# A decoder on eight cores: four static orders of work rewritten, and eight products of a constant tile ahead of the first tokens

### Which function is being tuned?

```python
x = x + _L0_attn_ref(_layernorm(x), ...)            # 8 heads, differential, layernorm, Wo
x = x + _L0_xattn_ref(_layernorm(x), ctx_1024, ...) # 3 rounds of slot attention with a GRU
x = x + _L0_ffn_ref(_layernorm(x), ...)             # 8 experts, top 2, squared relu, hidden 256
x = x + _L1_attn_ref(_layernorm(x), ...)            # causal, 8 heads of 128, one key and value head
x = x + _L1_xattn_ref(_layernorm(x), ctx_1024, ...) # 16 heads of 8, keys with strides 1, 2, 4, 8
x = x + _L1_ffn_ref(_layernorm(x), ...)             # softmax gates over 8 experts of 128x128
```

### Which lines change?

The four lists of `ORDER` are rewritten from the first letters to the last; each chain still takes the same steps in the same order. At its start VectorE fills `wvi` with ones. TensorE waits for that, and multiplies the tile with itself eight times into the PSUM bank `fused_psum[:, 0]`; nobody reads the result, and both places are written anew later. Only then TensorE waits for the first weights.

```diff
--- before.py
+++ after.py
@@ -94,6 +94,7 @@
 }
 
 
+IDLE_PRODUCTS = 8
 EARLY = {"c_ident": 128, "vectors": NV, "L0_attn_Wq": 128, "L0_attn_Wk": 128, "L0_attn_Wv": 128, "L0_attn_bv": 128,
          "c_hmask": 4, "lambdas": 4 * HD0}
 FUSED = {"L0_xattn_Wk": 128, "L0_xattn_Wq": 128, "L0_xattn_Wv": 128, "L0_attn_Wo": 128, "L0_xattn_gru_wih": 384}
@@ -105,29 +106,29 @@
 
 ORDER = {
     "pe": (
-        "aaawabbaabddccabcbbacacbcabdabcdaacbcddabcacbbcdacbddcbaadcbdadcdbbdaabddcccabbaaaddadccbaabbabcddbc"
...
-        "acbddcadbbcbcabaddadcdbacbbdcbddaadacbbdbdbdccdcaabbaabddacdaccbccbdbbcddbdbdd"
+        "aaabbabaabwccbbacaadcbdacbcabdadacbdbadcacabdbcddcbaadcbdacbdcdcaacdbbbdadaccaacbbaddaabdcacbbbabcdd"
...
+        "ddaadccacbcbbddadbdcacadaddbcdbbacabadcddccdcbbabaaaccddacdbabbcbcdccbdddbccdd"
     ),
     "act": (
-        "waababcaacdbbabcaacdwcbwwaabcbaccaddbdbcbcdcbawddcwwddbdaadcabbaadaaaccbbbcddabcbbacdcacbddbcdddaacb"
...
-        "bdacbdaccdbcabaadacdbcbbdbcddcdabbdbadbddcacbadbacdcbcdbdbd"
+        "waabbacaacbabbaadccdbwabacbawadcddbcwdbabdcbcwcdcdcaadbddawwcaabbaadbaccbababcddbbccadccbcddbaaddcdb"
...
+        "dcdabadaccbbabddaccadadbddccbbbdacdcdacdcbabacdcbdcabdcdbcd"
     ),
     "pool": (
-        "abcadaabcbbccdddabacabdcbacdadbbccddabcdabcdacaacacdbcacbddddbbbadbacacbadccbdbdacbdaaaaccccbbddbbdd"
+        "abacbdacbccbdadadabacbdbcaacdbdbccddabcdabcadaababacdcbbbacccddbddcadbacbdabcdcdabcdaaaabbccddbbccdd"
     ),
     "dve": (
-        "aawawwwabbbcwbcdcdadcwwawdwaabbcbbacccbdaadwawcwdbdbccbcaaaaadawbdbdabababdacwcbacwccbbacbdbdadbcdcd"
...
-        "bbdcdbdcdcacccdcccccacbababababbbbdbdbdabdbdcdadadadadddcccbccbbbcbdcbcccdddbdbdbbbddddd"
+        "aawawabwbbwbadadcccbwacbadwbwdbwcaccwcaadabwdbbddawbaaaacaccwdcddabababadbbabwccacccabbcbdbadwdbdwdc"
...
+        "dcdbcbcbadbbbcbdababbbabacdccddccdcccdcccdcbaddaddddacbaababbcdccbcdddbdcbdbcbcbccddddcd"
     ),
 }
 
@@ -360,6 +361,7 @@
         early_loaded, fused_loaded, late_loaded = sem("early_loaded"), sem("fused_loaded"), sem("late_loaded")
 
         set_vec = sem("set_vec")
+        idle_tile_set = sem("idle_tile_set")
         VALUES_SET, LNB_SET, ALL_SET = 6, 7, 8
         set_pe = sem("set_pe")
         set_act = sem("set_act")
@@ -404,6 +406,9 @@
         def _(pe):
             mm, tp = nc.tensor.matmul, nc.tensor.transpose
 
+            pe.wait_ge(idle_tile_set, 1)
+            for _ in range(IDLE_PRODUCTS):
+                mm(fused_psum[:, 0, 0:384], wvi[:, 0:128], wvi[:], start=True, stop=True)
             pe.wait_ge(early_loaded, 16)
 
             def programs(ch):
@@ -1283,6 +1288,7 @@
                     yield
                     dve.wait_ge(self.sem, value)
 
+            v.memset(wvi[:], 1.0).then_inc(idle_tile_set, 1)
             v.memset(mhalf[:], -0.5).then_inc(set_vec, 1)
             for ch in chains:
                 v.memset(ch.vaug[:], 1.0)
```

More of the change, by code:

```diff
@@ L107 @@
     "pe": (
-        "aaawabbaabddccabcbbacacbcabdabcdaacbcddabcacbbcdacbddcbaadcbdadcdbbdaabddcccabbaaaddadccbaabbabcddbc"
-        "ccadbbacdddabccdbaddacacbadbdcbabcdbcccadbaddcdabbacadacbadbcdbbacbdccacdbaddcdababcdacaabdcbdbcabcc"
-        "dcbaadadcddaabaccaacdccaccaccaccddacbbadbbbdbddadaddaddbbdddbdbbdaaabbdddababbbabaadbaadcaadacaadada"
-        "caaaccccaddbbaddbaabdbccddbdcaccbbccbbccaccbbccbccbccbbadcdacabccabddcaabcdabcbdccdcdabdccbcdcababbd"
-        "acbddcadbbcbcabaddadcdbacbbdcbddaadacbbdbdbdccdcaabbaabddacdaccbccbdbbcddbdbdd"
+        "aaabbabaabwccbbacaadcbdacbcabdadacbdbadcacabdbcddcbaadcbdacbdcdcaacdbbbdadaccaacbbaddaabdcacbbbabcdd"
@@ L113 @@
+        "acccbbdcddadccbadbadcdacbadbdcbbadbccadbaccdadbdabacadbabcbacdbdbcaaccbaccadaabadcbddabcdcbbaabbaadc"
+        "aabaacadcdbbcabdcbbdbacdaabbddaccaaacdbccacbcddabdcbddcbacbabcccaccacbdababbcaadcadacdadbbaddabddabb"
+        "adccbbacabccbddbbcdccdbabbcacbddaadcbbaccaddbcddbdabdcbdcbacabddaddbddcdbcbdcdbacadcdabcbadcbdbccadc"
+        "ddaadccacbcbbddadbdcacadaddbcdbbacabadcddccdcbbabaaaccddacdbabbcbcdccbdddbccdd"
     ),
     "act": (
-        "waababcaacdbbabcaacdwcbwwaabcbaccaddbdbcbcdcbawddcwwddbdaadcabbaadaaaccbbbcddabcbbacdcacbddbcdddaacb"
@@ L116 @@
-        "cadacadbbdabbccabccadcbdadbcdbdcabacadadcadbbdbbaccbaccadcdbadbdcdbcaacbdacadadbbdbccbcccabddaddadaa"
-        "caaacccacccaccaacccdbdbbbdbdddddddddbbbbbbbaaddaaaaaaabbacaddcabccbccbccbadcbdabccbddadcacbbcddcacba"
-        "bdacbdaccdbcabaadacdbcbbdbcddcdabbdbadbddcacbadbacdcbcdbdbd"
+        "waabbacaacbabbaadccdbwabacbawadcddbcwdbabdcbcwcdcdcaadbddawwcaabbaadbaccbababcddbbccadccbcddbaaddcdb"
+        "caadcdabbdbabcbacacdbdacbdcbaddabacdacabdcbbadcababcaccdbcaacbaabdacdbcdcbdbdbabcbaadaaadacdaccbdacb"
@@ L119 @@
+        "bcdabddabbbacddcbcbccbddcbccdcbccadcaddddddbddaabaaccaababdbbaabccdbbcabbcacadcddbdbcddbdccadadbcbca"
+        "dcdabadaccbbabddaccadadbddccbbbdacdcdacdcbabacdcbdcabdcdbcd"
     ),
     "pool": (
-        "abcadaabcbbccdddabacabdcbacdadbbccddabcdabcdacaacacdbcacbddddbbbadbacacbadccbdbdacbdaaaaccccbbddbbdd"
+        "abacbdacbccbdadadabacbdbcaacdbdbccddabcdabcadaababacdcbbbacccddbddcadbacbdabcdcdabcdaaaabbccddbbccdd"
     ),
     "dve": (
-        "aawawwwabbbcwbcdcdadcwwawdwaabbcbbacccbdaadwawcwdbdbccbcaaaaadawbdbdabababdacwcbacwccbbacbdbdadbcdcd"
@@ L125 @@
[L125 to L129, removed]
@@ L130 @@
-        "bbdcdbdcdcacccdcccccacbababababbbbdbdbdabdbdcdadadadadddcccbccbbbcbdcbcccdddbdbdbbbddddd"
+        "aawawabwbbwbadadcccbwacbadwbwdbwcaccwcaadabwdbbddawbaaaacaccwdcddabababadbbabwccacccabbcbdbadwdbdwdc"
+        "cdbcacbacaaabdcdddcdcdabdbbbaadcaaacccdbdddbbacbbbaccadacacddcbdabddbbbacbaaacadacdccbddbdbcabbdabaa"
+        "acabccbcccbabbaadaaacdbdcddcdcacaabcaabbabbabadadcadbadbdccbcbabcdacbbbbaabdcbaddaaddcdaabcccacccada"
+        "bbcbcaadacdaddaadadbcdcbadaabcbddaababadcadaacabcdadccbcccdbdbbbabbccabccdcacabdbbcbcbabbcababdabcac"
@@ L131 @@
+        "bccbcdcbadccdbccbddcbddcbbdacbdacdabdccaddbaddbdcddcddddcadabccadbbbdadaadbbddbdadabccbdccbbaaacbadd"
+        "ddcdcbdabbbbdcbcccdacaddbdbdcaccaccdbacdddbdaadcbcabdadbcadcdbadabacadadbccadabdcabacbabaadaacabadac"
+        "dcdbcbcbadbbbcbdababbbabacdccddccdcccdcccdcbaddaddddacbaababbcdccbcdddbdcbdbcbcbccddddcd"
     ),
```

### What did one profiled run look like?

How to read it: one execution, slowest core, us unless ns; L and a number is a source line. 1 busy time by engine, 2 the same in 40 slices (tenths; PEclk the granted TensorE clock), 3 DMA queues, 4 the chain that set the end, 5 groups by cost and what they waited for, 6 DMA issues and landing times.

```text
span 311.4 us, 5827 instructions; the slowest of 8 cores (307.0 to 311.4 us)
## 1 busy us (share of the span) xinstructions
PE 281.0 (90%) x1938; PEld 220.9 (71%) x1938; DVE 237.9 (76%) x930; ACT 194.4 (62%) x652; POOL 87.4 (28%) x120
## 2 busy tenths in 40 slices
PE   0699998899898988999999999999999998877994
PEld 0465454466896977899999997986799876545441
DVE  3865857867877777999745996975357698999985
ACT  1159998478889897586652115345779583654543
POOL 0455302465211011158342100201113123002344
PEclk9999999799999999999999999999999999999999
DMA  6993000000000000000000000000000000000001
GB/s 130 271 354 113 0 0 2 0 1 4 0 2 0 1 3 0 2 1 2 0 2 0 3 0 3 0 2 0 0 3 0 3 0 2 1 0 2 1 17 51
DMA packets 3941, 7.61 MB, mean 24 GB/s; under 512 B 447, under 2 KB 2555, under 8 KB 3784
## 3 DMA queue, kind: packets, MB, share of 16 engines
q1 hardware_dynamic: 3480, 6.15, 6.5%
q10 hardware_dynamic: 432, 1.10, 1.5%
HBM read 6.72 MB, written 0.52 MB: 23 GB/s over the span
## 4 chain that ended last, share of the span: by engine, by line
PE 66%; DVE 17%; ACT 9%; DMA 3%; issue 2%; POOL 2%; SPq 0%; DVEq 0%
PE PM L627 9%; PE PM L667 5%; PE PM L655 4%; PE PM L589 4%; PE PM L590 4%; PE PM L591 4%; PE PM L687 4%; PE PM L562 4%; DMA m_h<-in_x_dram 3%; PE PM L559 3%; PE PM L822 2%; PE PM L448 2%; ACT b_p L889 2%; PE PM L679 2%; DVE xn L1310 2%
## 5 line engine op out<-in xcount | busy, mean ns | idle before, releaser
L627 PE MATMUL PM<-wdn,m_h 128*128 128x128 f32 x256 | 31.1, 275 | 0.0
L627 PEld LDWEIGHTS PM<-wdn,m_h 128*128 128x128 f32 x256 | 30.0, 192 | 0.5 <-issue 0.5
L1030 ACT ACTIVATE b_p<-PM,b_nm 128x128 f32<-128x128 f32 x64 | 22.7, 379 | 12.2 <-DVE b_nm L1506 12.1
L1004 ACT ACTIVATE m_h<-PM 128x512 f32<-128x512 f32 x32 | 18.9, 597 | 9.6 <-PE PM L591 8.4
L1479 DVE SCALAR_TENSOR_TENSOR xc<-PM,m_w,xc 128x128 f32<-128x128 f32 x56 | 19.1, 346 | 6.0 <-PE PM L627 4.8
L1209 POOL TENSOR_TENSOR m_h<-m_h 128x512 f32<-128x512 f32 x16 | 17.8, 1124 | 16.4 <-ACT m_h L1004 16.4
L562 PEld LDWEIGHTS PM<-m_h 77*128 77x128 f32 x144 | 20.5, 191 | 1.4
L1219 POOL TENSOR_TENSOR b_p<-b_p,b_rs 128x512 f32<-128x512 f32 x8 | 8.3, 1040 | 47.0 <-DVE b_rs L1515 47.0
L562 PE MATMUL PM<-m_h 77*128 77x128 f32 x144 | 21.5, 276 | 0.0
L889 ACT ACTIVATE b_p<-PM,a_nm 128x128 f32<-128x128 f32 x64 | 18.8, 482 | 4.0 <-DVE a_nm L1346 4.0
L1506 DVE TENSOR_REDUCE b_nm<-PM 128x4 f32<-128x512 f32 x16 | 11.0, 689 | 11.1 <-PE PM L667 11.1
(11 more groups left out here) (295 smaller groups left out, 875.3 us busy)
## 6 DMA issues: line engine op xcount, KB each, us to landing
staging<-in_L_ffn_w_up_dram SPq DMA_DIRECT2D x2, 512.0 KB
wdn<-in_L_ffn_w_down_dram SPq DMA_DIRECT2D x1, 1024.0 KB
m_h<-in_x_dram SPq DMA_DIRECT2D x4, 128.0 KB, 9.4
staging<-in_L_attn_Wq_dram SPq DMA_DIRECT2D x1, 512.0 KB
wo<-in_L_attn_Wo_dram SPq DMA_DIRECT2D x1, 512.0 KB
fw<-in_L_ffn_expert_w_dram SPq DMA_DIRECT2D x1, 512.0 KB
out_dram<-xc SPq DMA_DIRECT2D x4, 128.0 KB, 1.7
b_p<-in_fused_dram ACTq DMA_DIRECT2D x1, 448.0 KB, 7.9
```

What stands on the lines that cost most here:

```text
L627: last = mm(ch.PB[:, f, (e % 4) * 128:(e % 4) * 128 + 128], ch.m_h[:, 2 * e + k, b * T:b * T + T], wdn[:, 2 * e + k, :], start=(k == 0), s ...
L1004: f(ch.m_hj[:, j, :], ch.PB[:, j % 2, :], ACT.Relu).then_inc(B["relu_r"].sem, 1)
L1030: last = f(ch.b_p[:, j, :], ch.PB[:, h, i * T:i * T + T], ACT.Exp, bias=ch.b_nm[:, j:j + 1], accum_out=ch.b_sum[:, j:j + 1])
```

### How long did it take before?

| what | value |
|---|---|
| time, median of 3 runs | 314.14 us (312.65 to 314.67) |
| span of the profiled execution, slowest core | 311.4 us (cores: 307.0 to 311.4) |
| TensorE busy | 281.0 us, 90% |
| VectorE busy | 237.9 us, 76% |
| ScalarE busy | 194.4 us, 62% |
| GpSimd busy | 87.4 us, 28% |
| chain that ended last | TensorE 66%, VectorE 17%, ScalarE 9%, DMA 3% |
| longest wait of TensorE | 10.2 us, for the first normalised tokens (line 419) |

### What happened to the run time?

New time over old: 0.9589, so faster.

The kernel after takes 301.79 us (median), the kernel before 314.61 us beside it: the ratio is 0.9589, with a 95% interval of 0.9555 to 0.9623. That is 12.8 us less, against 310.4 us forecast with a range down to 303.5 us. Runs in which the cores of one die show a lower granted clock (one of the five here, 341.96 us at 0.81 to 0.84) are left out of the comparisons.

The account below looks back on a forecast made before the run. The prediction took the time as TensorE's work plus its idle stretches: 314.1 us less 1.5 us for the products and 2.3 us for the lists gave 310.3 us. It predicted 310.4 us, range 303.5 to 316 us.

Parts of the forecast that it names:

- The step on the lists: After the start some 15 us of TensorE idle time; the new order, with work unchanged, takes out say 2.3 us.
- Products of the constant tile win 1.5 us: At the start, the faster pace shortens TensorE's first real products by 2.2 us, counted as 1.5 us at the kernel's end.
- They end near 7.3 us and delay nothing: Eight constant-tile products start near 1.3 us, take about 6 us and end before the first real product at 10.20 us.
- The full stretch: From 160 to 200 us TensorE has no idle time to give back.
- The way to the other side: One late operand stops all chains, 160 to 240 us opens 4 us of gaps, early gain nil: 316.5 us; slower by over 1%: 0.13.

### Why was the prediction wrong?

The direction was right, the size was not: 301.79 us measured, 310.4 us forecast, below the range. The terms of the forecast, 1.5 us for the products and 2.3 us for the lists, add up to 310.3 us.

**The main cause.** The rewritten lists bring the whole gain. With the new lists and without the products the kernel took 301.94 us (0.961 of the kernel before), with both parts 301.79 us, with the products alone 315.84 us (1.0054 of the kernel before).

**The step on the lists was mis-sized.** The forecast took some 15 us of TensorE's idle time after the start as what the order can win back, and counted 2.3 us of it, with no row that said how much. The new lists alone save 12.6 us. Two terms make up the saving, by the slowest cores of the two profiles. Time in the span without TensorE's work falls from 311.4 - 281.0 = 30.4 us to 300.3 - 277.5 = 22.8 us, by 7.6 us; of the 30.4 us, 10.2 us lie ahead of TensorE's first instruction, so 20.2 us could be won, not 15. In the stretch of 80 to 120 us alone TensorE is busy 38.53 us in place of 36.08 us. Its waits for VectorE at line 543 fall from 2.2 to 0.8 us, and those for ScalarE at line 778 from 2.2 to 0.6 us. And busy time itself falls by 3.5 us for the same 1938 instructions, which the forecast put at nothing, since it held the work for fixed. One part of that is the clock: in the kernel before, the mean granted clock is 0.95 in 40 to 60 us and 0.97 in 60 to 80 us, and with the new lists alone it is 1.00 in both. By these means 3.2 us were at the lower level of 1.2 GHz, which by an estimate from them lengthened the work by 1.6 us at most. The rest is not this fall of the clock: on three cores of the kernel before whose clock reads 1.00 there, TensorE is busy 279.1 to 279.6 us, still 1.6 us or more above 277.5 us. What makes up this rest stays open. The sum of the two terms, 11.1 us, is the difference of the two spans; the medians of the times differ by 12.6 us.

**"Products of the constant tile win 1.5 us": this step failed, too.** At the start they win what was forecast. Behind the products the first product of 128x256 took 0.70 us in place of 1.22 us. With the new lists, whose instructions can be compared one by one with and without the products, TensorE's 80th real instruction starts at 24.0 us in place of 26.2 us in the mean of the eight cores: a lead of 2.2 us, the very size that was forecast for the start. By the 121st instruction, at 33.3 us in place of 34.0 us, the lead is 0.7 us, and at the 701st still 0.6 us.

What was missing in the forecast is the last of the loads. ScalarE's list has a step of the weight preparation that needs all the weights that are loaded last. With the products ScalarE comes to it sooner, and on seven of the eight cores it then stands 0.4 to 2.8 us until the last load has landed. On the slowest core it stood 2.84 us, until 29.14 us, and behind this step was a copy of results that TensorE had ended at 27.98 us. ScalarE began that copy at 31.11 us, and TensorE idled 2.53 us for it. On the queues, the Trainium skill says in "TensorE: Matmul & The Clock Gate", section "Architectural detail: the array is 16× 32×32, not 1× 128×128", that ScalarE and VectorE take their instructions strictly in turn. The traces agree: the copy at 31.11 us came only after the step that stood.

The clock took a further part: on three cores, the two with the longest waits among them, the mean granted clock of 32 to 40 us is 0.79 to 0.81. These are the three slowest cores of the profile, so little of the lead is left where the time is measured. The mean of all cores' spans is 298.2 us with the products and 299.0 us without, over four runs each; the kernel's time differs by 301.94 - 301.79 = 0.15 us, nothing that can be told from zero.

Under the old lists the lead was lost earlier and turned into a loss of 1.3 us: on the slowest core the product of 128x256 took 0.70 us at 9.20 us and 1.22 us again at 16.78 us, after TensorE had waited 1.12 and 0.53 us for GpSimd and VectorE. In the mean of the cores TensorE's 41st real instruction starts 1.3 us later than in the kernel before.

**"They end near 7.3 us and delay nothing": missed too.** The eight products take 7.3 us on the slowest core, from 1.32 us on, and up to 8.2 us on another, not 6 us; the first real transposes follow them without a gap at 8.48 us. The forecast had read the 1.49 us of a 128x384 product as the time of two. It is that of one, which the profile shows as two instructions, and eight at that pace would have taken 11.9 us. That they took only 7.3 us is luck: the pace rose while they ran, from two or three instructions per us in the stretch of 2 to 5 us to five per us from 6 us on. The forecast had also looked at one core, whose tokens were normalised late, at 10.20 us; on three other cores of the kernel before the first transposes start at 7.2 to 7.5 us, before the products' end.

**The full stretch held.** From 160 to 200 us TensorE is busy 40.00 of 40 us before and after, as forecast; nothing was to be had there.

**The way to the other side that was named did not come.** The forecast feared that a late operand stops all chains and opens gaps in stretches that were full, together with a slower clock. The new lists do not do it in the full stretches; the wait for the last load in 24 to 32 us is the nearest thing to it. Lists put together from both orders do open gaps there: new until 120 us and old after it leaves TensorE busy 34.53 of 40 us behind the cut, at a mean clock of 0.79, and takes 322.69 us; the old order until 240 us and the new one after it takes 323.98 us.

### What carries over to other kernels?

Four interleaved chains in fixed lists are hard to size stretch by stretch. As an upper bound, count the idle time everywhere, and add the busy time that a low clock costs. A good order was not worth anything here when only a part of the span took it over from the other one, though a splice without catching up was not tried. Before speeding up the first work of an engine, follow the lead to the next step that waits for something which does not come sooner, here the last load: there the lead comes back as a wait, and on TensorE such a wait can also cost the clock. Look for that step on all engines, since a step of ScalarE that waits holds back the copies that TensorE needs. Count a kernel's products against the instructions that the profile shows before taking a time per product. Read the start from all cores, since the tokens' arrival differs between them by more than such a gain.

### What did the runs show of the hardware?

- TensorE's pace is won and lost within one kernel. Behind 7 us of products of a constant tile a 128x256 product takes 0.70 us in place of 1.22 us, and with the old lists it is back at 1.22 us at 16.78 us. In that stretch, 10 to 24 us, TensorE was busy 12.35 of 14 us with a mean granted clock of 0.76. Not all idle time costs it: the 0.47 us between the first transposes and that product left the pace as it was. The Trainium skill tells of this in "TensorE: Matmul & The Clock Gate", section "What's actually happening": the slow state is the default, and activity releases it. The traces agree.
- An fp32 product of 128x256 or 128x384 stands in the profile as two instructions: the eight products of the constant tile are 16 instructions more.
- The clock makes a bad order worse. Behind the cuts of the mixed orders at 120 and 240 us TensorE idled 5.5 to 6.3 us, and the mean granted clock of the same stretches was 0.73 to 0.79 on the slowest cores; with the new lists alone it is 1.00 in both.
- The granted clock of 10 to 24 us reads 1.00 with the new lists alone, although at its beginning the durations are those of the lower level: 1.22 us for the 128x256 product at 11.25 us, against 0.70 us behind the products of the constant tile. Ahead of the first change of level the durations tell more than that column.
- The arrival of the first tokens differs between cores and runs: first transposes at 7.2 to 10.8 us in the kernel before.
